# Summing a recommender tower's layers 0 and 1 in one pass, with layer 2's half-to-half copy in PSUM

## What was changed

Layers 0 and 1 are taken by two ScalarE instructions for each pair, one a chunk: from either half of the bank into one half of zs, layer 0 into partitions 0 to 63 and layer 1 into 64 to 127, with all 16 coordinates side by side. One VectorE reduction over 16 numbers then writes mlp_in directly, and their crossing copies and chunk additions are gone. Layer 2 is taken and reduced as before, but its one crossing copy goes into the PSUM tile stage instead of SBUF, so that one addition follows. `cross` moves on ScalarE from ahead of the takes of layer 0 to behind them and behind `x0_out`.

```diff
-        zs = sb("zs", [P, P, 2 * DC])
-        zvec = sb("zvec", [P, 3, P])
-        zcross = sb("zcross", [P, 2, P])
+        zs = sb("zs", [P, P, 4 * DC])
+        zvec = sb("zvec", [P, P])
...
             def take(g, layer, p):
                 if layer == 2:
                     act.wait_ge(blocks_used, used[4 * g + 2 + p, 3])
-                if p == 0 and 3 * g + layer > 0:
-                    act.wait_ge(zvec_ready, 3 * g + layer)
...
+                if layer == 0 and p == 0 and g > 0:
+
+                    act.wait_ge(zvec_ready, 2 * g)
+                for c in range(2):
+                    first = DC * (2 * p + c)
+                    last = nc.scalar.activation(
+                        zs[H * layer:H * (layer + 1), 0:SIZES[g], first:first + DC].rearrange("p b q -> p q b"),
+                        acc[H * c:H * (c + 1), BANK[layer][p], 0:cols(g)].rearrange("p (q b) -> p q b", q=DC), ACT.Relu)
+                last.then_inc(taken, 1)
+
+            def cross(g):
+
+                if g + 2 < G:
+                    act.wait_ge(x0_in_sbuf, g + 3)
+                else:
+                    act.wait_ge(y_ready, g)
+                act.wait_ge(zvec_ready, 2 * g + 2)
                 nc.scalar.activation(
...
+                    stage[0:H, 0:SIZES[g]], zvec[H:P, 0:SIZES[g]], ACT.Copy).then_inc(zcross_ready, 1)
...
                     take(g - 1, 2, 1)
                 xk_tiles(4 * g + 1)
-                if g > 0:
-                    cross(g - 1)
                 if g > 1:
                     y_out(g - 2)
                 take(g, 0, 0)
                 take(g, 0, 1)
                 if g + 1 < G:
                     x0_out(g + 1)
+                if g > 0:
+                    cross(g - 1)
                 xk_tiles(4 * g + 2)
...
+            def add_first_layers(g):
+                dve.wait_ge(taken, 6 * g + 4)
+                if g > 0:
+                    dve.wait_ge(h1_done, g)
+                nc.vector.tensor_reduce(
+                    mlp_in[:, 0, 0:SIZES[g]], zs[:, 0:SIZES[g]], AX.X, ALU.add).then_inc(zvec_ready, 1)
+
+            def add_last_layer(g):
+                dve.wait_ge(taken, 6 * g + 6)
...
+                nc.vector.tensor_reduce(
+                    zvec[:, 0:SIZES[g]], zs[:, 0:SIZES[g], 0:2 * DC], AX.X, ALU.add).then_inc(zvec_ready, 1)
 
             def add_chunks(g):
+                dve.wait_ge(zvec_ready, 2 * g + 2)
                 dve.wait_ge(zcross_ready, g + 1)
...
+                nc.vector.tensor_tensor(
+                    mlp_in[0:H, 1 + g % 2, 0:SIZES[g]], zvec[0:H, 0:SIZES[g]], stage[0:H, 0:SIZES[g]], ALU.add,
+                ).then_inc(mlp_in_ready, 1)
...
-                add_coordinates(g, 0)
                 for j in range(4):
                     for c in range(2):
                         products(4 * g + 2, j, c)
...
                     if j == 1:
-                        add_coordinates(g, 1)
+                        add_first_layers(g)
```

More of the change, by code:

```diff
@@ L44 @@
 BANK = [(0, 1), (2, 0), (1, 2)]
-MLP_ROWS = [(0, 0, 0), (1, H, 0), (2, 0, 1)]
 def build(nc, dense_t, ids, tables, w0_a, w0_b, w0_squares, w0_squares_first, w1, w2, wt1, bt1, wt2, bt2, wt3, out):
@@ L71, in build @@
         w_sq = sb("w_sq", [P, 2, H])
-        w_sq_first = sb("w_sq_first", [P, CHUNKS, H])
         w_cin = sb("w_cin", [P, 2, KT, H])
@@ L78, in build @@
         bt2_s = sb("bt2_s", [P, F2 // P])
-        zs = sb("zs", [P, P, 2 * DC])
-        zvec = sb("zvec", [P, 3, P])
-        zcross = sb("zcross", [P, 2, P])
+        zs = sb("zs", [P, P, 4 * DC])
+        zvec = sb("zvec", [P, P])
         mlp_in = sb("mlp_in", [P, 3, P])
         h1 = sb("h1", [P, F1 // P, P])
+        w_sq_first = h1[:, 0:2].rearrange("p i (c k) -> p (i c) k", k=H)
         h2 = sb("h2", [P, F2 // P, P])
@@ L594, in take @@
                     act.wait_ge(blocks_used, used[4 * g + 2 + p, 3])
-                if p == 0 and 3 * g + layer > 0:
-                    act.wait_ge(zvec_ready, 3 * g + layer)
-                nc.scalar.activation(
[L598 to L603, removed]
-                if g > 0:
[L605 to L610, removed]
+                    if p == 0:
+                        act.wait_ge(zvec_ready, 2 * g + 1)
+                    nc.scalar.activation(
+                        zs[:, 0:SIZES[g], DC * p:DC * (p + 1)].rearrange("p b q -> p q b"),
+                        acc[:, BANK[layer][p], 0:cols(g)].rearrange("p (q b) -> p q b", q=DC), ACT.Relu,
+                    ).then_inc(taken, 1)
+                    return
+                if layer == 0 and p == 0 and g > 0:
[12 more added lines that the diff above has]
+                act.wait_ge(zvec_ready, 2 * g + 2)
+                nc.scalar.activation(
+                    stage[0:H, 0:SIZES[g]], zvec[H:P, 0:SIZES[g]], ACT.Copy).then_inc(zcross_ready, 1)
             def h1_out(g):
@@ L734, in first_layer0, with add_chunks @@
                         ).then_inc(z_ready, 1)
[L736 to L744, removed]
+            def add_first_layers(g):
+                dve.wait_ge(taken, 6 * g + 4)
                 if g > 0:
                     dve.wait_ge(h1_done, g)
[L747 to L752, removed]
+                nc.vector.tensor_reduce(
[3 more added lines that the diff above has]
+                if g > 0:
+                    dve.wait_ge(mlp_in_ready, g)
+                nc.vector.tensor_reduce(
+                    zvec[:, 0:SIZES[g]], zs[:, 0:SIZES[g], 0:2 * DC], AX.X, ALU.add).then_inc(zvec_ready, 1)
+            def add_chunks(g):
+                dve.wait_ge(zvec_ready, 2 * g + 2)
+                dve.wait_ge(zcross_ready, g + 1)
+                nc.vector.tensor_tensor(
+                    mlp_in[0:H, 1 + g % 2, 0:SIZES[g]], zvec[0:H, 0:SIZES[g]], stage[0:H, 0:SIZES[g]], ALU.add,
+                ).then_inc(mlp_in_ready, 1)
             def iteration(g):
                 if g > 0:
-                    add_coordinates(g - 1, 2)
+                    add_last_layer(g - 1)
                 for j in range(4):
@@ L785, in _ @@
                 iteration(g)
-            add_coordinates(G - 1, 2)
+            add_last_layer(G - 1)
             add_chunks(G - 1)
```

## The computation

```python
# e: 32 embedding lookups of 16 numbers, B=2048 rows -> x0 [2048, 32, 16]
xk = x0
for W in (W0, W1, W2):                        # 32 x 32 x 64, 32 x 64 x 64, 32 x 64 x 64
    xk = relu(einsum('bmd,bhd,mhk->bkd', x0, xk, W))
    outs.append(sum(xk, axis=2))              # [2048, 64] a layer: the 16 coordinates added up
z = concatenate(outs, axis=1)                 # [2048, 192]
h = concatenate([z, dense_ctx], axis=1)       # [2048, 208]
h = maximum(h @ W_top1 + b_top1, 0); h = maximum(h @ W_top2 + b_top2, 0)
y = h @ W_top3                                # the tower
```

## Baseline

| what | before |
|---|---|
| time, median of 3 runs | 1205.94 us (1204.53 to 1208.21) |
| profiled execution: its own time | 1202.48 us |
| profiled execution: span | 1200.7 us |
| TensorE busy | 1114.9 us, 93% of the span |
| VectorE busy | 1119.4 us, 93% |
| ScalarE busy | 718.1 us, 60% |
| GpSimd busy | 953.4 us, 79% |

### One profiled run, no edit

The page is one execution under the profiler, slowest core; times in us unless marked ns, Lnnn a source line. Parts: engine busy times, 40 slices in busy tenths (PEclk is TensorE's granted clock), DMA queues, the critical chain, the costliest instruction groups (busy, mean ns, idle before and its releaser), DMA issues.

```text
span 1200.7 us, 14707 instructions
## 1 busy us (share of the span) xinstructions
PE 1114.9 (93%) x5376; PEld 418.6 (35%) x5376; DVE 1119.4 (93%) x580; ACT 718.1 (60%) x1249; POOL 953.4 (79%) x626
## 2 busy tenths in 40 slices
PE   0179999999999999999999999999999999999997
PEld 0023333343333334333333433333343433334333
DVE  0189999999999999999999999999999999999993
ACT  0045575766657565665756666575667657566762
POOL 7778878888888988888898888889888888946511
PEclk9989999999999999999999999999999999999999
DMA  3366535254643626464462546446263644616200
GB/s 97 124 221 196 155 110 180 82 188 145 191 159 106 198 70 188 144 199 152 124 189 69 185 137 205 145 130 208 55 194 118 205 145 129 215 50 209 91 1 1
DMA packets 67026, 171.35 MB, mean 143 GB/s; under 512 B 14380, under 2 KB 23484, under 8 KB 66956
## 3 DMA queue, kind: packets, MB, share of 16 engines
q1 hardware_dynamic: 49244, 161.74, 38.2%
q0 software_dynamic: 16384, 4.23, 5.6%
q10 hardware_dynamic: 1328, 4.47, 0.9%
HBM read 161.98 MB, written 8.40 MB: 142 GB/s over the span
## 4 chain that ended last, share of the span: by engine, by line
PE 56%; DVE 29%; issue 10%; POOL 2%; ACT 2%; DMA 1%; DVEq 0%; SPq 0%; ACTq 0%
PE acc L470 44%; DVE z L712 27%; PE acc L429 6%; PE stage L494 3%; POOL looked_up L324 2%; DVE zvec L741 2%; PE stage L483 1%; PE acc L443 1%; ACT xk L574 1%; PE stage L484 1%; DMA x_b<-x_scratch 1%; DVE z L731 0%; DMA x_scratch<-x_t 0%; PE stage L400 0%; DMA looked_up<-tbl,idx 0%
## 5 line engine op out<-in xcount | busy, mean ns | idle before, releaser
L712 DVE TENSOR_TENSOR z<-x_b,xk 128x2048 f32<-128x2048 f32 (+1 forms) x477 | 1039.1, 2241 | 5.2 <-ACT xk L574 5.0
L470 PE MATMUL acc<-z,w_cin 128*64 128x512 f32 x3764 | 900.5, 597 | 21.7 <-DVE z L712 18.9
L324 POOL DMA_INDIRECT looked_up<-tbl,idx x512 | 489.2, 955 | 148.9 <-issue 144.4
L470 PEld LDWEIGHTS acc<-z,w_cin 128*64 128x64 f32 x3764 | 300.2, 138 | 588.8 <-issue 559.6
L580 ACT ACTIVATE xk<-acc 32x512 f32<-32x512 f32 x512 | 288.8, 564 | 76.5 <-DVE z L712 70.0
L340 POOL TENSOR_TENSOR zp<-x_b,rep 128x2048 f32<-128x2048 f32 x60 | 273.0, 4575 | 6.0 <-issue 2.3
L574 ACT ACTIVATE xk<-acc 64x512 f32<-64x512 f32 x256 | 145.9, 570 | 213.6 <-DVE z L712 119.8
L354 POOL TENSOR_TENSOR zp<-x_b,xk_pool 128x2048 f32<-128x2048 f32 (+1 forms) x48 | 191.0, 3979 | 66.2 <-ACT xk_pool L588 24.5
L597 ACT ACTIVATE zs<-acc 128x512 f32<-128x512 f32 x96 | 104.8, 1128 | 101.5 <-DVE zvec L741 74.4
L470 PE MATMUL acc<-zp,w_cin 128*64 128x512 f32 x332 | 150.3, 592 | 0.0
L588 ACT ACTIVATE xk_pool<-acc 32x512 f32<-32x512 f32 x192 | 113.3, 590 | 2.9
(11 more groups left out here) (27 smaller groups left out, 202.8 us busy)
## 6 DMA issues: line engine op xcount, KB each, us to landing
x_b<-x_scratch SPq DMA_DIRECT2D x248, 512.0 KB, 7.4
rep<-x_scratch SPq DMA_DIRECT2D x32, 512.0 KB, 12.0
looked_up<-tbl,idx POOLq DMA_INDIRECT x512, 2.4
x_scratch<-x_t SPq DMA_DIRECT2D x31, 256.0 KB, 2.4
x_b<-x_scratch ACTq DMA_DIRECT2D x8, 512.0 KB, 12.6
sq<-x_scratch SPq DMA_DIRECT2D x15, 256.0 KB
w_cin<-w SPq DMA_DIRECT2D x2, 512.0 KB, 4.8
wt_s<-wt SPq DMA_DIRECT2D x1, 512.0 KB, 6.5
```

What stands on the lines that cost most here:

```text
L324: pool.indirect_dma_start(out=looked_up[0:SIZES[g], g % 2, m * D:(m + 1) * D], out_offset=None, in_=tables[m], in_offset=bass.IndirectOffs ...
L470: last = nc.tensor.matmul(to[H * c:H * (c + 1)], w_cin[:, layer - 1, k], rows_of((s, j, c), u), start=(k == 0), stop=(k == KT - 1))
L712: nc.vector.tensor_tensor(block_at((s, j, c))[:, 0:last], of_chunk(x0_b[:, at, 0:last], s // 4, c), xk[:, 2 * arr + c, 0:n].unsqueeze(1).t ...
```

## Expected

VectorE, by a small margin, was taken to set a group's period. About 16 us off it, capped at 13 us by TensorE's waits, plus 1.5 us at the end, of which some 12 us expected, gave 1194 us, range 1187 to 1204 us.

## Timing with the edit

Run time went down by 1.1%.

The changed kernel takes 1193.47 us (median of 4 runs, 1191.98 to 1196.08), beside 1207.08 us for the kernel before (4 runs). The ratio is 0.9892, 95% interval 0.9871 to 0.9913: 1.1% faster.

A forecast was written before the change was run, and what follows sets the result against it.

The forecast's parts named there:

- VectorE set the period and TensorE would give back its waits: In each group VectorE narrowly sets the pace; TensorE returns at most 13 us of its 18.9 us of waits.
- two copies and two additions fewer were forecast to save 1.5 us: Behind the last group, two copies and two additions fewer save another 1.5 us.
- two additions fewer save 2 x 0.456 = 0.91 us a group: On VectorE, two of three chunk additions leave each group, priced at their mean of 0.456 us: 0.91 us.
- The reduction over twice as many numbers at 2.3 us: On VectorE, two reductions of 1.20 us become one of 2.3 us, saving 0.1 us a group.
- A take at 1.03 us: On ScalarE, four takes a group become eight, at about 1.03 us each.
- ScalarE's path stays as long behind VectorE: Before step 4g+1, layer 0's take grows 1.03 us, but crossing copies of 0.95 us move away from ahead of it.
- a longer take would be the way to slower: Doubled-stride takes at 1.5 us hand the bank over about 1 us later each group: about 1221 us; slower's chance 0.10.
- moving the crossing copies matters by itself: Rival: TensorE waited 0.7 us in most groups for layer 0's take behind these ScalarE copies; no chance given.

## Review

### Why the prediction was right in its number, and where a step failed

**Main cause.** The kernel is faster because VectorE, which set the pace, lost 17.5 us of additions in all, until TensorE's own work set the pace. By an estimate from their median of 0.300 us, some 9.6 us of that are the work of the 32 additions that are gone, and some 7.5 us a wait for GpSimd's products, which came with both operands in SBUF. The work comes off VectorE in full only because the wait goes with it, and the wait goes because the addition that stays reads one operand from PSUM. With the crossing copy alone put back from PSUM into SBUF, the 16 additions took 24.1 us in place of 4.4 us, and the kernel was slower than the one before (ratio of their times 1.0026, interval 1.0003 to 1.0048; the changed kernel's is 0.9892).

**That VectorE set the period and TensorE would give back its waits: right.** A group took 69.57 us before, VectorE's own work, and 68.75 us after, TensorE's own. Fifteen times the difference and 1.2 us at the last group's tower make 13.5 us, beside 13.6 us measured. With one VectorE reduction of 1.20 us a group added to the changed kernel, the ratio to the kernel before was 0.9982 and the period 69.51 us. The waits for VectorE's blocks fell from 18.9 us to 7.3 us; TensorE's wait at the tower of the last group fell by 1.2 us, from 3.86 to 2.65 us, where two copies and two additions fewer were forecast to save 1.5 us.

**That two additions fewer save 2 x 0.456 = 0.91 us a group: the step that failed.** The mean of 456 ns was not the price of an addition. It was some 0.3 us of work and, on the first of three in 12 of the 16 groups, a wait for a GpSimd product that the profile counts as busy. With two additions alone left out of the kernel before, the one left took 1.05 us on average, for the wait fell to it; the period fell by 0.3 us to 69.26 us, and the ratio was 0.9956. The change saved 17.5 / 16 = 1.09 us a group because the addition that stays reads one operand from PSUM, which the prediction did not name as a saving at all. The sum came out near by luck: it was bounded by TensorE's waits, so any saving of VectorE above the 0.82 us a group that TensorE could give back leads to the same time, and without the operand in PSUM the saving would have stayed below. The operand in PSUM with all three additions kept was not run; at 0.27 us each they would take 13 us in place of 21.9 us, by this estimate 0.55 us a group, so neither half alone would bring all of the gain.

**The reduction over twice as many numbers at 2.3 us: right,** 2.28 us, and 1.8 us saved in all. **A take at 1.03 us: right,** four in a row took 4.28 us with half the partitions too, so eight cost about twice four.

**That ScalarE's path stays as long behind VectorE: right for the take, incomplete beyond it.** TensorE goes into step 4g+1 without a gap. But `x0_out` stands behind both takes: it began 3.4 us after the last copy for GpSimd before (581.51 to 584.90 us), and 4.9 us after it now (646.14 to 651.03 us). The transfers for the next group's squares start later by that, and they also took longer: from the start of `x0_out` to the square 19.8 us on average, where it was 18.7 us; why is open. ScalarE waits 64.8 us for them in place of 27.6 us, and VectorE 12.2 us for xk in place of 5.0 us. In the changed kernel's trace:

```profile
877.02 0.63 ACT L551 ACTIVATE sq<-sq 128x512 f32<-128x512 f32 x1 [3.89 <-DMA sq<-x_scratch]
877.67 2.33 ACT L573 ACTIVATE xk<-acc 64x512 f32<-64x512 f32 x4
878.85 8.88 DVE L722 TENSOR_TENSOR z<-x_b,xk 128x2048 f32<-128x2048 f32 x4 [0.83 <-ACT xk L573]
```

VectorE's slack under TensorE pays for this, but little is left: three small ScalarE copies a group put ahead of the takes of the changed kernel brought the ratio to 0.9979, and the same copies put behind `x0_out` left it at 0.9914. As the takes and `x0_out` were both put off, their shares are not shown apart; VectorE's idle time behind the square speaks for `x0_out`. So the forecast that a longer take would be the way to slower pointed at the right engine, but by way of the bank; the way that these traces show is that of the transfers.

**That moving the crossing copies matters by itself: hardly.** Moved alone in the kernel before, to behind the takes and `x0_out`, they gave a ratio of 0.9986 (0.9973 to 0.9999).

The forecast of 1194 us (1187 to 1204 us) stands against 1193.47 us measured.

### What to carry to other kernels

Look at the shortest and the longest of a small VectorE instruction before its mean is used as a price: a spread of 0.27 to 1.71 us, as here, was a wait booked as work, and leaving out instructions handed it to the one that stayed. Where GpSimd works on SBUF alongside, one operand in PSUM can be worth as much as fewer instructions, and can be what makes fewer instructions pay. When two engines are balanced to 1%, follow not only the buffer that the bottleneck waits for, but also the transfers that the lengthened engine starts late.

### What the runs showed of the hardware

- A VectorE addition of 64x128 numbers from two SBUF operands took 0.27 to 0.32 us where it did not have to wait. One that began inside a GpSimd product lasted until about the product's end, 1.71 us at the longest in the kernel before, 2.94 us in the kernel with two additions left out and 3.81 us with the crossing copy in SBUF. With one operand in PSUM it took 0.270 to 0.280 us in all 16 groups of the changed kernel, also amid a product. The Trainium skill ("SBUF — State Buffer", section "Who interferes with whom") has this as a lock on a port that VectorE shares with GpSimd, taken for the whole instruction; these durations agree.
- A ScalarE take of 512 numbers a partition that writes them 16 numbers apart into zs took 1058 ns on 128 partitions and on 64, beside 590 ns for a relu of 512 numbers written side by side into SBUF (xk_pool, 32 partitions). With 8 numbers apart, in the kernel before, it took 1128 ns.
